# VectorE's order at the opening of a turn: low parts ahead of the statistics of x1, a context row ahead of the last head's maximum

### Which function is being tuned?

```python
# block 1 (GNN), two layers per graph, h = x at first
m_left  = h @ W_left[l].T ;  m_right = h @ W_right[l].T
u = bilinear scores h @ m_left.T and h @ m_right.T, picked by triu / tril of adj
e = exp(u / sqrt(H)) * adj
attention = e / (sum(e, axis=2) + 1e-10)
h = relu(layer_norm(attention @ (h @ W_lin[l].T + b_lin[l])))
x1 = layernorm(x + h)
# block 2 (attention), 12 heads of 32 columns
q, k, v = x1 @ Wq + bq, x1 @ Wk + bk, x1 @ Wv + bv
scores = q @ k.T / sqrt(32) + beta * adj, -9e15 where adj is 0
out = layernorm(x1 + softmax(scores) @ v)
```

### What was edited?

On VectorE alone, two moves. The low parts of projections 1 and 2 are made ahead of block_stats() (the statistics of x1) and no longer behind it. And context_stats() is taken apart into context_row() for each row and context_moments(); the first row of layer 1 goes ahead of heads(11). The statistics of each row now signal a semaphore of their own, row_stats, in place of a step of vec_step.

```diff
-                def context_stats(layer):
-                    for i in range(SC):
-                        bank = shared(f"ctx{layer}", i)
...
-                        last = nc.vector.bn_stats(stats[:, i, :], c[:, i, :])
-                    own_step(last, n)
+                def context_row(layer, i):
+                    bank = shared(f"ctx{layer}", i)
...
+                    nc.vector.bn_stats(stats[:, i, :], c[:, i, :]).then_inc(sig["row_stats"], 1)
+
+                def context_moments(layer):
+                    dve.wait_ge(sig["row_stats"], count("row_stats", n, SC * layer + SC))
                     waits_apart(dve)
                     nc.vector.bn_aggr(mv[:, 0, :], stats[:, 0, :])
                     nc.vector.bn_aggr(mv[:, 1, :], stats[:, 1, :]).then_inc(sig["var_ready"], 1)
...
                 project(0, 0)
-                block_stats()
                 project(0, 1)
                 project(0, 2)
+                block_stats()
                 project(0, 3)
                 normalise_x1()
...
-                context_stats(0)
+                context_row(0, 0)
+                context_row(0, 1)
+                context_moments(0)
...
+                context_row(1, 0)
                 heads(11)
-                context_stats(1)
+                context_row(1, 1)
+                context_moments(1)
                 additive_mask()
                 scale_rows()
```

More of the change, by code:

```diff
@@ L60 @@
     "e_hi1": SC, "e_lo1": SC, "c_ready": SC * LAYERS, "var_ready": LAYERS + 1,
-    "t_ready": SC, "h_hi": DC, "h_lo": DC, "rows_shifted": 1, "y_ready": 1, "stats_ready": 1, "x1_ready": 1,
+    "t_ready": SC, "h_hi": DC, "h_lo": DC, "rows_shifted": 1, "y_ready": 1, "row_stats": SC * LAYERS, "stats_ready": 1, "x1_ready": 1,
     "masked_ready": 1, "amask_ready": 1, "x1t_lo": DC, "qk_lo": DC, "v_ready": SC, "max_done": HEADS,
@@ L783, in _ @@
             own = [0]
-            VEC_STEPS = 7
+            VEC_STEPS = 5
             def own_step(ins, graph):
@@ L894, in mask_exponentials @@
                         .then_inc(sig["e_lo1"], 1)
-                def context_stats(layer):
+                def context_row(layer, i):
                     if not gnn:
                         return
-                    for i in range(SC):
-                        bank = shared(f"ctx{layer}", i)
[L902 to L907, removed]
-                        last = nc.vector.bn_stats(stats[:, i, :], c[:, i, :])
-                    own_step(last, n)
+                    bank = shared(f"ctx{layer}", i)
+                    dve.wait_ge(sig["ctx_filled"], count("ctx_filled", n, SC * layer + i + 1))
+                    nc.vector.scalar_tensor_tensor(c[:, i, :], b_lin_bc[:, layer, :], bank[:, D:D + 1],
+                                                   bank[:, 0:D], ALU.mult, ALU.add)
+                    nc.vector.tensor_scalar(eps_sum[:, i:i + 1], bank[:, D:D + 1], EPS_SUM, EPS_STD, ALU.add, ALU.mult)\
+                        .then_inc(sig["c_ready"], 1)
+                    dve.wait_ge(sig["c_ready"], count("c_ready", n, SC * layer + i + 1))
+                    nc.vector.bn_stats(stats[:, i, :], c[:, i, :]).then_inc(sig["row_stats"], 1)
+                def context_moments(layer):
+                    if not gnn:
+                        return
+                    dve.wait_ge(sig["row_stats"], count("row_stats", n, SC * layer + SC))
                     waits_apart(dve)
```

### Where does the old version spend its time?

How to read it: one execution, slowest core, us unless ns; L and a number is a source line. 1 busy time by engine, 2 the same in 40 slices (tenths; PEclk the granted TensorE clock), 3 DMA queues, 4 the chain that set the end, 5 groups by cost and what they waited for, 6 DMA issues and landing times.

```text
span 1824.9 us, 45729 instructions
## 1 busy us (share of the span) xinstructions
PE 1760.0 (96%) x13338; PEld 1637.4 (90%) x13338; DVE 1406.1 (77%) x4397; ACT 1002.6 (55%) x2860; POOL 536.9 (29%) x742
## 2 busy tenths in 40 slices
PE   7999999999999999999999999999999999999975
PEld 7999999999999999999999999999999999999964
DVE  4778778778778778778778777778778778778773
ACT  3365655565655565655565655565555565555554
POOL 2222223232223233223232223232233232233312
PEclk8999999999999999999999999999999999999987
DMA  5123232223232223232223222223222223322212
GB/s 176 40 65 89 75 83 60 69 69 89 75 83 59 69 71 89 75 83 57 69 73 89 75 77 61 69 75 85 79 73 63 69 76 81 83 68 67 70 50 70
DMA packets 132124, 136.75 MB, mean 75 GB/s; under 512 B 21632, under 2 KB 119680, under 8 KB 132096
## 3 DMA queue, kind: packets, MB, share of 16 engines
q1 hardware_dynamic: 132096, 136.41, 28.0%
HBM read 48.24 MB, written 12.58 MB: 33 GB/s over the span
## 4 chain that ended last, share of the span: by engine, by line
PE 74%; DVE 17%; issue 5%; SPq 1%; DMA 1%; ACT 1%; DVEq 1%; POOL 0%; POOLq 0%; ACTq 0%
PE psum L343 19%; PE psum L345 18%; PE psum L344 18%; PE psum L377 8%; PE psum L512 5%; PE psum L393 4%; DVE n_lo_sb L861 2%; DVE c_sb L959 2%; DVE stats_sb L908 2%; DVE c_sb L903 2%; DVE stats_sb L978 2%; DVE scores_sb L1030 1%; DVE c_sb L950 1%; PE psum L480 1%; PE psum L469 1%
## 5 line engine op out<-in xcount | busy, mean ns | idle before, releaser
L697 ACT ACTIVATE probs_sb<-scores_sb,neg_max_sb 128x256 f32<-128x256 f32 x768 | 381.5, 499 | 103.2 <-DVE neg_max_sb L1030 103.1
L1030 DVE CUSTOM_DVE_ANT_0 scores_sb<-psum,amask_sb 128x256 f32<-128x256 f32 x768 | 291.1, 421 | 111.6 <-PE psum L512 93.4
L343 PE MATMUL psum<-act_hi_sb,w_hi_sb 128*128 128x256 f32 x1152 | 338.5, 294 | 7.6 <-DVE w_lo_sb L830 4.9
L345 PE MATMUL psum<-act_hi_sb,w_lo_sb 128*128 128x256 f32 x1152 | 327.4, 284 | 0.0
L344 PE MATMUL psum<-act_lo_sb,w_hi_sb 128*128 128x256 f32 x1152 | 327.3, 284 | 0.0
L343 PEld LDWEIGHTS psum<-act_hi_sb,w_hi_sb 128*128 128x128 f32 x1152 | 222.0, 193 | 20.7 <-issue 20.7
L377 PE MATMUL psum<-ident_sb,probs_sb 128*128 128x128 f32 x1536 | 235.0, 279 | 5.6 <-ACT probs_sb L697 3.0
L618 ACT ACTIVATE probs_t_sb<-psum 128x512 f32<-128x512 f32 x320 | 185.2, 589 | 87.5 <-PE psum L377 73.0
L344 PEld LDWEIGHTS psum<-act_lo_sb,w_hi_sb 128*128 128x128 f32 x1152 | 222.3, 193 | 0.0
L345 PEld LDWEIGHTS psum<-act_hi_sb,w_lo_sb 128*128 128x128 f32 x1152 | 221.9, 193 | 0.0
L377 PEld LDWEIGHTS psum<-ident_sb,probs_sb 128*128 128x128 f32 x1536 | 175.6, 141 | 34.8 <-ACT probs_sb L697 9.7
(11 more groups left out here) (111 smaller groups left out, 4422.9 us busy)
## 6 DMA issues: line engine op xcount, KB each, us to landing
qk_stack_sb<-qk_sb SPq DMA_DIRECT2D x1152, 64.0 KB, 2.0
xt_raw_sb<-xt SPq DMA_DIRECT2D x32, 384.0 KB, 3.4
x_rows_sb<-x SPq DMA_DIRECT2D x32, 384.0 KB, 3.0
out<-o_sb SPq DMA_DIRECT2D x32, 384.0 KB, 2.7
adj_rows_sb<-adj SPq DMA_DIRECT2D x32, 256.0 KB, 2.6
adjt_rows_sb<-adjt SPq DMA_DIRECT2D x32, 256.0 KB, 2.6
scores_sb<-w_gnn SPq DMA_DIRECT2D x2, 576.0 KB, 7.1
probs_sb<-w_gnn SPq DMA_DIRECT2D x2, 576.0 KB, 8.7
```

The source lines that it names most:

```text
L343: nc.tensor.matmul(dst, a_hi, b_hi, start=first, stop=False)
L345: return nc.tensor.matmul(dst, a_lo, b_hi, start=False, stop=last)
L697: last = nc.scalar.activation(probs[:, k % 3, i, :], scores[:, k % 3, i, :], ACT.Exp, bias=neg_max[:, k, i:i + 1], scale=-1.0, accum_out=p ...
L1030: last = nc.vector.tensor_tensor_reduce(out=scores[:, h % 3, i, :], in0=ring("qk", h)[:, i * S:(i + 1) * S], in1=amask[:, i, :], scale=-1. ...
```

### How long did it take before?

| what | value |
|---|---|
| median of three runs | 1826.77 us (1825.33 to 1827.5) |
| the profiled execution, its time / its span | 1826.77 us / 1824.9 us |
| PE busy | 1760.0 us (96%) |
| PEld (weight loads) busy | 1637.4 us (90%) |
| DVE busy | 1406.1 us (77%) |
| ACT busy | 1002.6 us (55%) |
| POOL busy | 536.9 us (29%) |
| chain that ended last | PE 74%, DVE 17%, issue 5% |

### Faster or slower?

The kernel needs nearly the same time, 0.45% more.

The changed kernel takes 1836.35 us (median of five runs, 1835.65 to 1836.95), the kernel before on the same chip 1827.5 us (1825.33 to 1829.35). The ratio is 1.0045, 95% interval 1.0034 to 1.0057: slower by 0.45%. The profiled execution took 1836.73 us, its span is 1834.9 us.

The account below looks back on a forecast made before the run. TensorE was taken as the bound, fed late by VectorE. Removing its 1.0 us stall, mostly given back at the third transpose, left 0.2 to 0.25 us a turn, about 7 us over 31 turns: 1820 us, range 1808 to 1828 us.

Parts of the forecast that it names:

- the context row fills a gap: VectorE, ahead of the last head's maximum: layer 1's context row fills about 0.45 us, so the whole opening comes 0.45 us earlier.
- strongest way to the other side: The row's own waits eat the 0.45 us gap; each turn 0.2 us longer, 1833 us; slower by over 0.2%: 0.10.
- where the gain is handed back: Third transpose of x1: TensorE, a microsecond ahead, waits for the low part freeing its bank until 1062.7, before about 1062.9.
- The last low part: VectorE's lin_lo, which frees the bank the third transpose of x1 writes: ends at 1062.7, where it ended at 1062.21 before.
- What stays is 0.2 to 0.25 us a turn: Gain left per turn after the wait at the third transpose of x1; over 31 turns about 7 us, giving 1820 us.

### Why was the prediction wrong?

**The main cause.** Taking the low parts of projections 1 and 2 ahead of the statistics of x1 removes TensorE's stall of 1.0 us a turn, but it makes VectorE's chain from the statistics to the transposed x1 start later by the 1.2 us that those two low parts take, 0.72 us net of what the moved context row gives. The low part of projection 4 then ends 0.50 us later in the turn than before. TensorE, unstalled, meets that chain a few microseconds on: it waits 0.78 us at the third transpose of x1, whose bank is free only after the low part of projection 4, and 0.22 us at the queries, the first product that needs the low parts of x1. With the low parts moved alone the kernel took 1850.72 us, with the context row moved alone 1813.87 us, against 1827.5 us before and 1836.35 us for both. With the bank freed early and ScalarE's splits reordered, so that neither gate holds TensorE, the same low parts ahead of the statistics gave 1800.72 us. So the move was sound for TensorE, and its gain was given back at two gates behind it.

**Right: the context row fills a gap.** About 0.45 us was forecast. From the start of the reading of the values ahead of it (line 802) to the additive mask (line 846) VectorE took 4.23 us before and 3.76 us after, 0.47 us less. Before, then after:

```profile
1045.23 0.42 DVE L802 TENSOR_TENSOR o_sb<-psum,recip_sb 128x256 f32<-128x256 f32 x1
...
1049.46 0.42 DVE L846 TENSOR_SCALAR amask_sb<-adj_rows_sb 128x512 f32<-128x512 f32 x1
```

```profile
1048.38 0.42 DVE L802 TENSOR_TENSOR o_sb<-psum,recip_sb 128x256 f32<-128x256 f32 x1
...
1052.14 0.42 DVE L846 TENSOR_SCALAR amask_sb<-adj_rows_sb 128x512 f32<-128x512 f32 x1
```

Moved alone, the row was worth 0.44 us a turn. The prediction's strongest way to the other side was that this gap would not be won, giving 1833 us; the time came near that figure, but for another reason.

**Right: where the gain is handed back.** Forecast was a wait for the last low part ahead of the third transpose, which would start about 0.2 us earlier than before. After the change it starts 19.67 us behind the cast of x (1065.92 - 1046.25), where it started 19.83 us behind it before (1062.48 + 0.44 - 1043.09): 0.16 us earlier. The wait totals 29.1 us, and was 0 before. The last low part was forecast to end 0.5 us later in the turn, and ended 0.50 us later (19.62 against 19.12 us behind the cast).

**Wrong: "What stays is 0.2 to 0.25 us a turn".** The sum took the 0.2 to 0.25 us by which the third transpose comes earlier for the gain of the whole turn, as if that transpose were the last gate. It put what lies between the transpose and the queries at nothing. Two terms lay there.

First, the 0.16 us had shrunk to 0.10 us when TensorE came to the values of the last heads. The third transpose is the last two of six matmuls. After the wait TensorE took 0.37 us from their start to the next product (1065.92 to 1066.29), where before all six ran without a break and these two took 0.31 us (1062.92 to 1063.23).

Second, and deciding the sign, the low parts of x1 came late. VectorE's addition of two blocks in SBUF, 0.29 us in every one of 128 cases before, took 0.83 us once in nearly every turn (53.8 us in all against 37.3), since it now started inside a GpSimd instruction that also reads SBUF. The low parts of x1 stand right behind it. That turned a lead of 0.10 us into a lag of 0.20 us (21.34 against 21.14 us from the cast to the queries). With GpSimd's instruction held back until the addition was done, the addition took 0.29 us, the wait vanished, a turn took 54.83 us in place of 55.11 and the kernel 1827.87 us, the same as before. So the loss against the kernel before rests on this overlap, and the absence of a gain on the bank. Together the three differences, the lead of 0.16 us in place of 0.2 to 0.25, the 0.06 us behind it and the 0.30 us up to the queries, make up the distance from the forecast to the measured 0.21 us a turn on the other side.

**Not in the forecast: the last turn.** A turn is 0.21 us longer, and at the last turn's normalisation the changed kernel is 5.3 us behind. The other 4.7 us of the 10.0 us between the two profiled spans arise in the last turn alone. Its instructions are the same in number, TensorE is busy 36.33 us there against 33.37, at a granted clock of 0.68 on the mean against 0.75. Windows from the last normalisation to the end, before and after, in the columns window, length, busy time of PE, PEld, DVE, ACT and POOL, granted clock, DMA share and GB/s:

```profile
1771.10:1824.90 53.80, 33.37 (x222) 25.69 (x222) 20.59 (x79) 22.61 (x71) 11.78 (x13) 0.75 0.23 59
```

```profile
1776.40:1834.90 58.50, 36.33 (x222) 26.99 (x222) 20.69 (x79) 22.59 (x71) 11.76 (x13) 0.68 0.21 55
```

That stretch took 53.8 to 58.5 us over the seven kernels profiled, out of step with the length of their turns: 53.9 us with the low parts alone (55.60 us a turn), 57.4 us without the overlap (54.83). It also hides a small gain in the latter: that kernel was 2.6 us ahead at the last normalisation and then lost 3.6 us. These are single profiled executions, and executions of one and the same kernel lie as far apart: the kernel before took 1824.03 us in one, at a mean granted clock of 0.988, and 1830.36 us in another, at 0.985. So the 4.7 us can't be put down to the change; the medians are 8.85 us apart, of which the loop accounts for 5.3. Why the clock falls more in one last turn than in another was not isolated; it stays open.

### What carries over to other kernels?

A stall taken from the bounding engine is worth only the distance to the next thing it must wait for. Before summing, follow the delayed chain past the first gate, here past the bank to the operands of the next product, and give each gate its slack, which is the distance by which the unstalled engine would come earlier and still find it open; the gain is at most the smallest slack among them. Before reordering an engine, look also at what the shifted instructions will run beside on the other engines: here an addition of 0.29 us took 0.83 us beside a new neighbour, so durations in the old trace hold only for the old neighbours.

### What did the runs show of the hardware that was not expected?

- VectorE's 128x128 float32 addition with both inputs and the output in SBUF took 0.29 us by itself and 0.83 us when it started 0.05 us into a GpSimd subtraction of 0.73 us that reads SBUF. It ended 0.15 us after GpSimd did, so it looks held rather than slowed. A VectorE subtraction with one input in PSUM ran beside the same GpSimd instruction without any change (1.08 us for three).
- The same happens the other way round, between instructions that share no tile. In the turn shown of the changed kernel, a GpSimd selection that takes 0.29 us by itself started 0.22 us into VectorE's addition of two SBUF inputs (line 973), took 1.01 us and ended 0.16 us after it. That speaks against the shared tile u_sb as the reason of the 0.83 us.

```profile
1057.23 1.07 DVE L973 SCALAR_TENSOR_TENSOR c_sb<-c_sb,x_rows_sb 128x768 f32<-128x768 f32 x1
```

```profile
1057.45 1.01 POOL L1179 TENSOR_SCALAR_AFFINE_SELECT umask_sb<-adj_rows_sb 128x128 f32<-128x128 f32 x1
```

- The last turn, which has gaps on TensorE, ran at a mean granted clock of 0.68 to 0.75 of 2.4 GHz with the same 222 matmuls in each of the seven profiles, and its length differed by up to 4.7 us between kernels whose instructions there are the same in number.
